# Router logits token by token, one layer-norm chain for three groups, the combine-weight copy on ACT, and an attention loop written out

## The chip, the cores and the metric

The kernel runs on one core of a Trainium2 chip. The metric is the time of one execution on the device, in microseconds. All six layers of the network stand in one program, and nothing of the input is computed ahead on the host; the host only lays arrays out.

## What is computed

x is 2048 tokens of 128 channels, fp32. Six layers follow one another, each with a layer norm in front and a residual behind:

```
x = x + 0.5 * ffn0(layernorm(x))    # F0a
x = x +       attn0(layernorm(x))   # A0: 16 heads of 8, causal
x = x + 0.5 * ffn0(layernorm(x))    # F0b
x = x + 0.5 * ffn1(layernorm(x))    # F1a
x = x +       attn1(layernorm(x))   # A1: one head of 128, rope, no mask
x = x + 0.5 * ffn1(layernorm(x))    # F1b

def ffn0(x):   # 8 experts of 512, all of them computed for every token
    gate = softmax(x @ w_gate.T)                      # w_gate: (8, 128)
    cw = gate kept at its two largest, else 0
    return sum_e cw[:, e] * (gelu(x @ W1[e] + b1[e]) @ W2[e] + b2[e])

def ffn1(x):   # 16 experts of 128 and a shared one
    scores = sigmoid(x @ gate_w.T)                    # gate_w: (16, 128)
    cw = 2.826 * scores kept at the 8 largest of scores + bias, over their sum
    y = sum_e cw[:, e] * ((silu(x @ g[e].T) * (x @ u[e].T)) @ d[e].T)
    return y + the shared expert, with weight 1
```

## The kernel before

Every fp32 product is made of three fp32r matmuls on a high and a low half (`split3`): the high half is a rounded copy, made by ACT, the low half the rest, made by DVE. So each operand costs an ACT and a DVE instruction of 128x512 (or 1024) elements.

Tokens are handled in four groups (g 0 to 3) of 512, each of four tiles of 128. A layer needs, for each group, a **prelude**: the statistics of the layer norm (`pre_dve_stats`: four bn_stats, four bn_aggr, then a chain of 12 instructions on 128x4 elements that makes the inverse root by Newton steps, each waiting for the one before), `pre_dve_normalise` (four tensor_scalar into `xn`), four transposes on PE, `xT_hi` on ACT, `xT_lo` on DVE. A feed-forward layer goes on with the router: logits with the gate as stationary operand, each gate column repeated 16 or 8 times to fill 128 columns (`pre_pe_logits`), a copy of 128x512 to SBUF on ACT (`pre_act_logits`, tile lgT), four transposes back to tokens (`pre_pe_route`), an exp on ACT (`route0_act`, `route1_act`; it needs a table load before and one after), the choice of the experts in nine or ten steps on DVE (`route0_dve_a`, `route0_dve_b`, `route1_dve`; the last step writes cwpad), four transposes of cwpad on PE (`pre_pe_cw`) and the copy to cwT on DVE (`pre_dve_cw`). SP then stores cwT to DRAM and spreads its rows over the partitions (cwb0, cwb1a, cwb1b).

The order of all engines is written out by hand. A prelude is a Python generator, and the main loop of the group before it takes it on by `go_on(prelude, steps)` at places given in tables: in F0 by `steps` in `f0_dve` and by the expert numbers in `f0_pe` and `f0_act`, in F1 by PE_STEPS, ACT_STEPS, DVE_STEPS and NEXT_DVE. An entry `12: (2, 2, 1)` in DVE's tables means: at expert 12 take two steps before hs_lo, two between hs_lo and hs, one after hs. In groups 0 and 1 of F1 NEXT_DVE takes on the prelude after the next as well.

The main loop of F0 (`f0_pe`, `f0_act`, `f0_dve`): for each of 8 experts PE makes four times three matmuls up and four times three down, ACT gelu and h_hi, DVE h_lo (two a expert) and the scaling and sum with cwb0. The main loop of F1 (`f1_pe`, `f1_act`, `f1_dve`, `f1_pool`): for each of 17 experts PE makes gate, up, and the down of four experts before, three matmuls each; ACT silu (sg) and hs_hi; POOL multiplies sg by the weights (sgw); DVE makes hs = sgw x up and hs_lo. PE's gate of expert e waits for the silu of expert e - 2, its up for hs of expert e - 3 (`f1_pe`).

The engines have one queue each, in order. Group 3 of a layer takes on the first prelude of the next one (`next_dve`; before an attention that is `start_dve`, 45 steps, and `f1_dve_finish` makes what is left of them in one go). In A0, `a0_steps` places the prelude of F0b (steps P0 to P4) among the blocks of attention, and gives PSUM banks in turn. In A1, units of 256 queries are handled; unit 0 stands alone, units 1 to 5 are a hardware loop (`a1_units`), units 6 and 7 take the prelude of F1b along.

## Time and profile before

| | us |
|---|---|
| median of three runs | 1585.5 |
| lowest and highest of them | 1584.0, 1588.7 |
| profiled execution | 1583.9 |
| its span, first to last instruction | 1581.8 |

Mean granted TensorE clock of the span: 0.952. Busy time in the span: PE 1430.7 us (90%), DVE 1146.5 (72%), ACT 955.0 (60%), POOL 414.3 (26%).

The stages of that execution, by the first instructions of each main loop: opening 0 to 24 us, F0a 24 to 240, A0 240 to 806, F0b 806 to 1009, F1a 1009 to 1206, A1 1206 to 1390, F1b 1390 to 1582.

How to read it: the clock is given as a share of full speed, 1.0 being 2.4 GHz and 0.5 being 1.2 GHz. In the timeline a row gives its start, its length and in brackets how long the engine sat idle before it and whose end released it. Consecutive instructions on an engine overlap a little at their ends, so the length of a row is more than what it adds to a queue; start to start is the better measure. Times of groups of instructions are means over their shapes unless the shapes are kept apart.

### The profile page before, as it was taken

To read this page: it belongs to the slowest core of one execution; us is meant where nothing else is said; L and a number is where in the kernel's file an instruction comes from. 1 tells how busy PE (TensorE), PEld (TensorE's weight loads), DVE (VectorE), ACT (ScalarE), POOL (GpSimd) and SP (SyncE) were. 2 spreads that over 40 slices of the span, in tenths; PEclk is the share of its full clock that TensorE was granted. 3 is DMA by queue.
4 is the path that set the end of the run, shared out by engine and by line. 5 is a ranking of instruction groups with operands and counts; after the bars stand their busy time and mean duration, and the time that the engine had idled before them with its cause. 6 is when DMAs were issued, how large, how long until landed. Compare 5 with 4: busy or idle time off the path is not lost.

```text
span 1581.8 us, 21577 instructions
## 1 busy us (share of the span) xinstructions
PE 1430.7 (90%) x7100; PEld 1016.6 (64%) x7100; DVE 1146.5 (72%) x2685; ACT 955.0 (60%) x1645; POOL 414.3 (26%) x536
## 2 busy tenths in 40 slices
...
DMA packets 23944, 67.99 MB, mean 43 GB/s; under 512 B 2592, under 2 KB 13088, under 8 KB 19552
## 3 DMA queue, kind: packets, MB, share of 16 engines
...
## 4 chain that ended last, share of the span: by engine, by line
PE 64%; DVE 20%; ACT 7%; issue 6%; POOL 2%; DMA 0%; DVEq 0%; ACTq 0%; POOLq 0%
PE ps L459 11%; PE ps L460 10%; PE ps L461 10%; PE ps L1186 9%; PE ps L1204 8%; PE ps L1167 8%; DVE hs L946 4%; ACT hs_hi L888 3%; DVE hs_lo L919 2%; DVE h_lo L744 2%; DVE xn L435 1%; PE ps L1597 1%; ACT prob L1289 1%; DVE ps L1314 1%; DVE mx L1317 1%
## 5 line engine op out<-in xcount | busy, mean ns | idle before, releaser
L1289 ACT ACTIVATE prob<-ps 128x512 f32<-128x512 f32 (+3 forms) x640 | 300.0, 538 | 131.0 <-PE ps L1204 128.3
L1317 DVE TENSOR_REDUCE mx<-ps 128x1 f32<-128x384 f32 (+2 forms) x384 | 220.0, 602 | 64.1 <-PE ps L1186 64.0
L1186 PE MATMUL ps<-kT_m,qT_m 128*128 128x512 f32 (+3 forms) x640 | 220.0, 425 | 5.5 <-POOL qT_m L1388 1.9
L733 ACT ACTIVATE h<-ps,b1T 128x512 f32<-128x512 f32 x256 | 165.9, 683 | 73.4 <-PE ps L461 43.0
L1186 PEld LDWEIGHTS ps<-kT_m,qT_m 128*128 128x128 f32 x640 | 116.8, 198 | 126.8 <-DVE mx L1317 58.2
L744 DVE TENSOR_TENSOR h_lo<-h,h_hi 128x1024 fp32r<-128x1024 f32 x128 | 159.4, 1251 | 39.6 <-ACT h_hi L738 39.1
L919 DVE TENSOR_TENSOR hs_lo<-hs,hs_hi 128x512 fp32r<-128x512 f32 x136 | 123.9, 911 | 82.0 <-ACT hs_hi L888 81.0
L1314 DVE CUSTOM_DVE_ANT_0 ps<-ps,maskw 128x512 f32<-128x512 f32 (+3 forms) x256 | 155.9, 625 | 36.7 <-PE ps L1186 36.3
L843 POOL TENSOR_TENSOR sgw<-sg,cwb1a 128x512 f32<-128x512 f32 x64 | 85.2, 1332 | 305.4 <-ACT sg L905 287.5
L888 ACT ACTIVATE hs_hi<-hs 128x512 fp32r<-128x512 f32 x136 | 85.7, 630 | 120.1 <-DVE hs L946 120.0
L1167 PE MATMUL ps<-prob,vq 128*32 128x512 f32 (+3 forms) x1280 | 150.1, 541 | 1.4 <-POOL prob L1378 1.2
L738 ACT ACTIVATE h_hi<-h 128x1024 fp32r<-128x1024 f32 x128 | 135.8, 1061 | 4.1
L1204 PE MATMUL ps<-qT_b,xT_hi 128*128 128x512 f32 (+3 forms) x384 | 122.4, 391 | 3.9 <-ACT prob L1289 3.5
L905 ACT ACTIVATE sg<-ps 128x512 f32<-128x512 f32 x136 | 80.7, 593 | 69.3 <-PE ps L461 65.8
L459 PE MATMUL ps<-xT_hi,M 128*128 128x512 f32 x272 | 115.8, 426 | 6.5 <-DVE hs L946 5.5
L459 PE MATMUL ps<-h_hi,W 128*128 128x512 f32 x256 | 103.7, 405 | 12.4 <-DVE h_lo L744 12.3
L461 PE MATMUL ps<-xT_hi,M 128*128 128x512 f32 x272 | 111.5, 410 | 0.0
L460 PE MATMUL ps<-xT_lo,M 128*128 128x512 f32 x272 | 111.5, 410 | 0.0
L459 PE MATMUL ps<-xT_hi,W 128*128 128x512 f32 x256 | 108.0, 422 | 0.8 <-DVE x L1342 0.8
L843 POOL TENSOR_TENSOR sgw<-sg,cwb1b 128x512 f32<-128x512 f32 x64 | 84.7, 1327 | 84.5 <-ACT sg L905 74.8
L460 PE MATMUL ps<-xT_lo,W 128*128 128x512 f32 x256 | 102.8, 401 | 0.0
L461 PE MATMUL ps<-xT_hi,W 128*128 128x512 f32 x256 | 102.6, 401 | 0.0
...
## 6 DMA issues: line engine op xcount, KB each, us to landing
...
```

The source lines that it names most:

```text
L459: nc.tensor.matmul(o, w_hi, m_hi, start=start, stop=False)
L460: nc.tensor.matmul(o, w_hi, m_lo, start=False, stop=False)
L461: return nc.tensor.matmul(o, w_lo, m_hi, start=False, stop=stop)
L733: nc.scalar.activation(h[:, c, :], ps[:, c, :], ACT.Gelu, bias=b1T[:, e * CH + c:e * CH + c + 1]).then_inc(h_done, 1)
L744: nc.vector.tensor_tensor(h_lo[:, slot:slot + 2, :], h[:, 2 * pair:2 * pair + 2, :], h_hi[:, slot:slot + 2, :], ALU.subtract).then_inc(h_l ...
L843: nc.gpsimd.tensor_tensor(sgw[:, j % 2, :], sg[:, (j + 1) % 3, :], cwb1[q % 2][:, j % CW1, :], ALU.mult).then_inc(sgw_done, 1)
L1167: last = nc.tensor.matmul(ps[32 * hd:32 * hd + 32, 7, jd * P:], vq[:, kt, 9 * hd:9 * hd + 32], prob[:, (u % 2) * 4 + hd, jd * P:], start=k ...
L1186: nc.tensor.matmul(o, qT_m[:, g % 2, hd, t * P:(t + 1) * P], kT_m[:, k0:k1], start=True, stop=True).then_inc(mx_ps, 1)
L1204: nc.tensor.matmul(ps[:, 4 + i % 3, jd * P:], keys, queries[:, jd * P:], start=True, stop=True).then_inc(s0_ps, 1)
L1289: nc.scalar.activation(prob[:, (u % 2) * 4 + hd, jd * P:], ps[:, 4 + i % 3, jd * P:], ACT.Exp, scale=SCALE0).then_inc(exp0_done, 1)
L1314: nc.vector.tensor_tensor_reduce(out=ps[:, bank, 0:w], in0=ps[:, bank, 0:w], in1=maskw[:, GW - w:], scale=1.0, scalar=NEG, op0=ALU.add, op ...
L1317: nc.vector.tensor_reduce(out=mx0[:, g % 2, t, hd, c:c + 1], in_=ps[:, bank, 0:w], axis=AX.X, op=ALU.max).then_inc(mx_done, 1)
```

## The change

1. **Logits token by token.** The normalised tokens (xT_hi, xT_lo) are now the stationary operand and the gate, 8 or 16 columns wide, the moving one: three matmuls for each of four tiles, 12 in all. They come out with tokens on partitions, so the copy lgT and the transposes back are gone, and a prelude has three steps on PE instead of four. The gates are no longer widened to 128 columns.
2. **Layer norm's small chain for groups 1 to 3 at once** (`batch_dve_stats`): in group 0 of each feed-forward layer 12 bn_stats, 12 bn_aggr and one chain of 12 instructions on 128x12; groups 1 and 2 then only have the normalise for the next one. Before, each of them had statistics and a chain of its own.
3. **The copy to cwT on ACT** (`pre_act_cw`) for groups 1 to 3 of the F1 layers.
4. **Other places for the steps**, by new tables. In F1, groups 1 and 2: exp at expert 5 rather than 7, routing on DVE at experts 6 to 9 rather than 7 to 9, PE's transposes of cwpad at 11 rather than 10. In group 0: logits at 9 rather than 8, transposes of cwpad at 13 as before, one routing step before hs_lo of expert 11. In F0, PE's transposes of cwpad at expert 6 rather than 7.
5. **A1's loop over units 1 to 5 is written out**, and steps of F1b's prelude in units 6 and 7 are fewer by one on PE and on ACT.

The core of the diff:

```diff
-        bst = sb("bst", [P, GT, 6])
-        mv = sb("mv", [P, GT, 2])
-        nt = sb("nt", [P, 4, GT])
+        bst = sb("bst", [P, 3 * GT, 6])
+        mv = sb("mv", [P, 3 * GT, 2])
+        nt = sb("nt", [P, 4, 3 * GT])
...
-        gate_hi = [sb(f"gate{i}_hi", [P, P], F32R) for i in range(2)]
-        gate_lo = [sb(f"gate{i}_lo", [P, P], F32R) for i in range(2)]
+        gate_hi = [sb(f"gate{i}_hi", [P, e], F32R) for i, e in enumerate((E0, E1))]
+        gate_lo = [sb(f"gate{i}_lo", [P, e], F32R) for i, e in enumerate((E0, E1))]
...
+        def batch_dve_stats(dve, n, layer, xsem, xcount):
+
+            wait(dve, xsem, xcount)
+            base = layer * LNB
+            m = (GROUPS - 1) * GT
+            for t in range(m):
+                nc.vector.bn_stats(bst[:, t, :], x[:, GT + t:GT + t + 1, :]).then_inc(lnb_step, 1)
+                if t % GT == GT - 1:
+                    yield
+            wait_apart(dve, ln_step, n * LN, dve_turn)
+            wait_apart(dve, lnb_step, base + m, dve_turn)
+            for t in range(m):
+                nc.vector.bn_aggr(mv[:, t, :], bst[:, t, :]).then_inc(lnb_step, 1)
+                if t % GT == GT - 1:
+                    yield
             v, y, a, b = (nt[:, i, :] for i in range(4))
...
+            yield from inverse_root(dve, lnb_step, base + 2 * m, v, y, a, b, mv[:, :, 1])
...
         def pre_pe_logits(pe, n, g, kind, bank=7):
             pe.wait_ge(xT_done, n + 1)
-            split3(pe, ps[:, bank, :], gate_hi[kind][:], gate_lo[kind][:], xT_hi[:, ds(g * GW, GW)], xT_lo[:, ds(g * GW, GW)]).then_inc(lgT_ps, 1)
-
-        def pre_act_logits(act, r, bank=7, lg=lgT):
-            act.wait_ge(lgT_ps, r + 1)
-            wait(act, lg_ps, r)
-            nc.scalar.activation(lg[:], ps[:, bank, :], ACT.Copy).then_inc(lgT_done, 1)
-
-        def pre_pe_route(pe, r, bank=7, lg=lgT):
-            pe.wait_ge(lgT_done, r + 1)
+            e = (E0, E1)[kind]
             for t in range(GT):
-                last = nc.tensor.transpose(ps[:, bank, t * P:(t + 1) * P], lg[:, t * P:(t + 1) * P], identf[:])
+                w = slice(g * GW + t * P, g * GW + (t + 1) * P)
+                last = split3(pe, ps[:, bank, t * e:(t + 1) * e], xT_hi[:, w], xT_lo[:, w], gate_hi[kind][:], gate_lo[kind][:])
             last.then_inc(lg_ps, 1)
...
+        def pre_act_cw(act, r, g):
+            act.wait_ge(cw_ps, r + 1)
+            nc.scalar.activation(cwT[:, g, :], ps[:, 7, :], ACT.Copy).then_inc(cwT_done, 1)
...
+        def inner_dve(dve, n, r, g, kind, layer, xsem, xcount):
+
+            if g == 1:
+                yield from batch_dve_stats(dve, n, layer, xsem, xcount)
+            pre_dve_normalise(dve, n, g, layer)
+            yield
+            yield from routed_dve(dve, n, r, g, kind, bool(kind))
...
-        PE_STEPS = ({6: 1, 8: 1, 10: 1, 13: 1}, {0: 1, 3: 1, 6: 1, 10: 1}, {0: 1, 3: 1, 6: 1, 10: 1}, {6: 1, 8: 1, 10: 1, 13: 1})
-        ACT_STEPS = ({7: 1, 9: 1, 11: 1}, {1: 1, 4: 1, 7: 1}, {1: 1, 4: 1, 7: 1}, {7: 1, 9: 1, 11: 1})
-        EARLY_DVE = {0: (2, 2, 1), 1: (2, 2, 1), 2: (1, 1, 1), 3: (1, 1, 0), 7: (0, 0, 1), 11: (0, 2, 2), 12: (2, 2, 1), 14: (0, 0, 1)}
-        NEXT_DVE = {12: (1, 1, 1), 13: (1, 1, 1), 14: (1, 1, 1), 15: (1, 1, 1), 16: (1, 1, 1)}
-        LATE_DVE = {1: (0, 0, 1), 7: (0, 1, 2), 8: (1, 1, 1), 9: (1, 1, 1), 11: (0, 0, 1)}
-        DVE_STEPS = (EARLY_DVE, LATE_DVE, LATE_DVE, EARLY_DVE)
+        PE_STEPS = ({6: 1, 9: 1, 13: 1}, {0: 1, 3: 1, 11: 1}, {0: 1, 3: 1, 11: 1}, {5: 1})
+        ACT_STEPS = ({7: 1, 11: 1, 14: 1}, {1: 1, 5: 1, 12: 1}, {1: 1, 5: 1, 12: 1}, {6: 1})
+        DVE_STEPS = ({0: (2, 2, 2), 1: (2, 2, 2), 2: (2, 2, 2), 3: (1, 0, 0), 7: (0, 0, 1), 11: (1, 1, 2), 12: (1, 2, 2)},
+                     {1: (0, 0, 1), 6: (0, 1, 1), 7: (1, 1, 1), 8: (1, 1, 1), 9: (1, 0, 0)},
+                     {1: (0, 0, 1), 6: (0, 1, 1), 7: (1, 1, 1), 8: (1, 1, 1), 9: (1, 0, 0)},
+                     {0: (1, 1, 1), 1: (1, 1, 1), 2: (1, 1, 1), 3: (1, 1, 1), 4: (1, 1, 1), 7: (0, 0, 1), 9: (1, 1, 1), 10: (1, 1, 1), 11: (1, 1, 1), 12: (1, 1, 1), 13: (1, 1, 1)})
+        NEXT_DVE = {15: (0, 0, 1)}
...
-                if e in (2, 3, 4, 7):
+                if e in (2, 3, 6):
                     go_on(prelude)
...
+        F0_FIRST = ((3, 3, 3, 3), (3, 3, 1, 0), (0, 0, 0, 1), (0, 0, 0, 2), (0, 0, 0, 1), (2, 2, 1, 1), (0, 0, 0, 1), (0, 0, 0, 0))
+        F0_INNER = ((1, 0, 0, 0), (0, 0, 0, 0), (0, 0, 0, 1), (0, 0, 0, 2), (0, 0, 0, 1), (2, 2, 1, 1), (0, 0, 0, 1), (0, 0, 0, 0))
+        F0_LAST = ((2, 2, 2, 3), (3, 3, 0, 0), (0, 0, 0, 1), (0, 0, 0, 0), (0, 0, 1, 2), (2, 2, 1, 1), (0, 0, 0, 1), (0, 0, 0, 0))
...
-                steps = ((2, 2, 2, 3), (3, 3, 0, 0), (0, 0, 0, 1), (0, 0, 0, 0), (0, 0, 0, 2), (0, 0, 3, 4), (0, 0, 0, 1), (0, 0, 0, 0))[e]
+                steps = (F0_FIRST, F0_INNER, F0_INNER, F0_LAST)[g][e]
...
+                if e == 0:
+                    pe.wait_ge(cwT_done, r + 1)
                 go_on(prelude, PE_STEPS[g].get(e, 0))
...
         def a1_units(eng, unit, prelude):
             unit(eng, 0, True, False)
-            with eng.Fori(1, UNITS - 2) as r:
+            for r in range(1, UNITS - 2):
                 unit(eng, r, False, False)
```

## Rows read from the trace of the kernel before

**Rows 1.** Table by stage, F1a and F1b: stretch, length, busy PE PEld DVE ACT POOL, clock.
```profile
1009.00:1206.00 197.00, 167.12 (x698) 129.96 (x698) 153.80 (x344) 94.51 (x158) 86.79 (x66) 0.94 0.23 84
...
1390.00:1576.00 186.00, 159.30 (x662) 124.44 (x660) 137.52 (x265) 92.50 (x154) 85.00 (x64) 0.94 0.22 80
```

**Rows 2.** PE's waits in F1a, F1b, F0a: releaser, us in total, times, longest.
```profile
PE ps L535 <- DVE cwpad L579: 15.3, 3, 7.1
...
PE ps L535 <- DVE cwpad L579: 16.3, 3, 6.8
...
PE ps L459 <- DVE h_lo L744: 6.6, 3, 5.1
```

**Rows 3.** Timeline of DVE: first hs of four groups of F1; the last residual.
```profile
1012.22 0.69 DVE L946 TENSOR_TENSOR hs<-sg,ps 128x512 f32<-128x512 f32 x1
...
1064.84 0.69 DVE L946 TENSOR_TENSOR hs<-sg,ps 128x512 f32<-128x512 f32 x1
...
1159.54 0.69 DVE L946 TENSOR_TENSOR hs<-sg,ps 128x512 f32<-128x512 f32 x1
...
1537.20 0.69 DVE L946 TENSOR_TENSOR hs<-sg,ps 128x512 f32<-128x512 f32 x1
...
1575.61 0.69 DVE L923 SCALAR_TENSOR_TENSOR x<-ps,x 128x512 f32<-128x512 f32 x1 [2.40 <-PE ps L856]
```

**Rows 4.** Timeline of DVE, undisturbed experts of F1a's group 0.
```profile
1024.38 0.68 DVE L946 TENSOR_TENSOR hs<-sgw,ps 128x512 f32<-128x512 f32 x1
1025.76 0.69 DVE L919 TENSOR_TENSOR hs_lo<-hs,hs_hi 128x512 fp32r<-128x512 f32 x1 [0.70 <-ACT hs_hi L888]
1026.37 0.68 DVE L946 TENSOR_TENSOR hs<-sgw,ps 128x512 f32<-128x512 f32 x1
```

**Rows 5.** F1a's group 2: timelines of PE and DVE, table of one stretch behind.
```profile
1138.37 1.11 PE L535 MATMUL ps<-identf,cwpad 128*128 128x128 f32 x4 [4.10 <-DVE cwpad L579]
...
1138.30:1144.00 5.70, 5.63 (x16) 4.56 (x17) 3.36 (x6) 1.13 (x3) 1.28 (x1) 0.50 0.01 3
...
1136.99 0.66 DVE L946 TENSOR_TENSOR hs<-sgw,ps 128x512 f32<-128x512 f32 x1
...
1138.95 0.68 DVE L946 TENSOR_TENSOR hs<-sgw,ps 128x512 f32<-128x512 f32 x1
...
1143.31 0.68 DVE L946 TENSOR_TENSOR hs<-sgw,ps 128x512 f32<-128x512 f32 x1
```

**Rows 6.** F1a's groups of instructions by form (busy us, mean ns); one of A1's timeline.
```profile
L421 DVE TENSOR_TENSOR nt<-nt 128x4 f32<-128x4 f32 x18 | 6.3, 348 | 0.3
...
L552 DVE TENSOR_SCALAR r_sc<-r_ex 128x64 f32<-128x64 f32 x3 | 3.8, 1279 | 0.0
...
L540 DVE COPY cwT<-ps 128x512 f32<-128x512 f32 x3 | 2.0, 677 | 0.0
...
1359.78 0.19 DVE L552 TENSOR_SCALAR r_sc<-r_ex 128x64 f32<-128x64 f32 x1
```

**Rows 7.** Timeline of DVE where POOL is idle: F0b's first group, F1a's end.
```profile
813.15 0.86 DVE L402 BATCH_NORM_STATS2 bst<-x 128x6 f32<-128x128 f32 x4
814.16 0.38 DVE L406 BATCH_NORM_AGGREGATE mv<-bst 128x2 f32<-128x6 f32 x4
...
1201.20 0.16 DVE L427 SCALAR_TENSOR_TENSOR nt<-nt 128x4 f32<-128x4 f32 x1
1201.40 1.11 DVE L435 TENSOR_SCALAR xn<-x,mv,nt 128x128 f32<-128x128 f32 x4
```

**Rows 8.** Timeline of the opening: the logits' copy and transposes.
```profile
16.25 0.60 ACT L470 ACTIVATE lgT<-ps 128x512 f32<-128x512 f32 x1 [2.46 <-PE ps L461]
...
16.90 1.11 PE L475 MATMUL ps<-identf,lgT 128*128 128x128 f32 x4 [0.69 <-ACT lgT L470]
```

**Rows 9.** Timeline of PE: small matmuls in F0a; the turn of A1's loop.
```profile
55.33 0.61 PE L979 MATMUL ps<-a0up,a0raw 64*128 64x12 f32 x4
...
1266.49 0.19 PEld L459 LDWEIGHTS ps<-k_hi,q_hi 128*128 128x128 f32 x1 [0.16 <-issue]
```

More of the change, by code:

```diff
@@ L433, in pre_dve_normalise @@
+        def pre_dve_normalise(dve, n, g, layer=None):
+            t0 = 0
+            if layer is None:
+                dve.wait_ge(ln_step, n * LN + 20)
+            else:
+                t0 = (g - 1) * GT
+                dve.wait_ge(lnb_step, layer * LNB + LNB)
             wait(dve, xn_ps, n)
             for t in range(GT):
-                nc.vector.tensor_scalar(xn[:, t, :], x[:, ds(g * GT + t, 1), :], mv[:, t, 0:1], y[:, t:t + 1],
-                                        ALU.subtract, ALU.mult).then_inc(ln_step, 1)
+                nc.vector.tensor_scalar(xn[:, t, :], x[:, ds(g * GT + t, 1), :], mv[:, t0 + t, 0:1], nt[:, 1, t0 + t:t0 + t + 1],
+                                        ALU.subtract, ALU.mult).then_inc(ln_step, LN - 3 if layer is not None and t == 0 else 1)
@@ L694, in f0_pe_back, with f0_pe @@
             last.then_inc(y0t_ps, 1)
-        def f0_pe(pe, g, u, n, first, split, prelude, weights=None):
+        def f0_pe(pe, g, u, n, r, first, split, prelude, weights=None):
             pe.wait_ge(xT_done, n + 1)
```

113 lines of the change are left out of this document (53 added, 60 removed).

## Prediction

> **What bounds the kernel now.** I read the table by stage first. It gives two layers of the second kind (F1a 1009 to 1206 us, F1b 1390 to 1576) in which PE is busy 167 and 159 us of 197 and 186 at a mean clock of 0.94 [rows 1]. The chain of work that ended last is made of PE for the most part, so what can be had is the time in which PE waits or runs at half clock. PE's waits tell where that is: in each F1 layer 15.3 and 16.3 us in three waits for one line, the DVE instruction that writes cwpad, the longest 7.1 us; in F0a only 6.6 us in three waits for h_lo [rows 2]. F0 is dense. F1 is where the change has to act.
>
> How much an F1 group could give: group 0 of F1a takes 1064.84 - 1012.22 = 52.6 us, groups 1 and 2 together 94.7, and the last group of F1b, which carries no prelude at all, 1575.61 - 1537.20 = 38.4 with its tail [rows 3]. Take some 2.5 of tail off (an estimate) and add some 3 us that PE needs for a prelude: 38.9. Group 0 lies 13.7 us over that and groups 1 and 2 8.4 each, some 30 us a layer.
>
> The steady loop shows who sets the pace: hs to hs is 1.99 us, and in it DVE does hs (0.68) and hs_lo (0.69) and waits 0.70 for ACT's hs_hi [rows 4]. PE's nine matmuls take about 2.11: the 35.9 us of the last group by 17 experts. So DVE has 0.7 us per expert for nothing, **after hs and before hs_lo**; an instruction between hs_lo and hs lengthens the loop. This tells which of the moved steps cost.
>
> **F1: the wait for cwpad, groups 1 and 2.** In group 2 PE has waited 4.10 us when cwpad comes, then runs 5.7 us at clock 0.50, 1.2 GHz, the lower of its two levels, busy for 5.63 [rows 5]. The change puts the transposes of cwpad one expert later (10 to 11) and has the routing done before hs_lo of expert 8. PE's next work would then be held by hs of experts 8 and 9 alone, the latter begun at 1136.99. That frees PE for all but about 0.6 of the 4.1 us, and half of 5.63, 2.8 us, is what the low clock cost: upper end 3.5 + 2.8 = 6.3. But DVE sets the pace behind it: hs of expert 10 began at 1138.95, that of 11 at 1143.31 [rows 5]; at 1.99 it could be 1140.95, so the lower end is 2.4, less 0.6 if the copy of the weights, now on ACT ahead of the silu of expert 12, shows. I take 3.0, nearer the lower end, since DVE is only 0.12 us per expert quicker than PE and can't catch up. Group 1 also loses the next group's chain, 15 steps in experts 12 to 16, five of them between hs_lo and hs: 1.0 (0.5 to 3). Group 1: **-4.0**, group 2: **-3.0**.
>
> **F1: group 0.** Three terms. (a) The 7.1 us wait. The first routing step (1.28 us beside POOL, 0.19 in A1 where POOL is idle [rows 6]) moves into DVE's wait for ACT's two table loads; bn_stats, bn_aggr (1.25) and two small steps of the next group go from between routing steps. I take 3.8 (2 to 7, the whole wait). (b) The logits move from expert 8 to 9 and the copy of the logits on ACT (0.60 [rows 8]) goes, where the silu of expert 9 stands behind it: 2.0 (0.6 to 3.9). The copy of cwT, 0.68 on DVE [rows 6], fell into the free gap, so moving it to ACT gains nothing there; it stands in the place that the logits' copy leaves. (c) The batch. Twelve bn_stats instead of four ahead of the first hs and hs_lo: 8 x 0.86/4 + 8 x 0.38/4 = 2.5 us more DVE work [rows 7]; I count 1.3 on the path, since half falls in gaps. The 18 small steps of expert 0 to 2 stand where 14 stood. In all 3.8 + 2.0 + 1.0 (its own share of the chain of group 1) - 1.3 = **-5.5**.
>
> **The small chain.** Twelve instructions for groups 1 to 3 at once in place of 36. An instruction on 128x12 elements should cost as one on 128x4, 0.16 alone [rows 7], since the first routing step, on 128x64, takes 0.19 alone; beside POOL the mean of 18 of them is 0.348, twice the bare time [rows 6]. 24 x 0.3 = 7.2 us of DVE work go in each F1 layer, but they are the means by which the terms above come, not a further sum. In F1 an instruction that meets POOL's multiply waits for it: 1.279 against 0.19. The Trainium skill, page "SBUF — State Buffer", section "Who interferes with whom", has it that a DVE instruction with two SBUF inputs or in a two-port mode and a GpSimd instruction that reads SBUF lock each other out for a whole instruction; by that rule the wide instruction waits once where three waited, and the price does not grow with width. The same rule says that the eight extra statistics, with one input each, add no locks if they run outside such a mode; by it the batch costs its bare time even beside POOL.
>
> **F1a's end.** The start of A1 that runs in group 3 gets 31 of its 45 steps done instead of 26, so the five left over (three small ones and a normalise of 1.11 [rows 7]) leave the stretch in which DVE works alone before A1's first instructions: 3 x 0.2 + 1.1 + 0.2 = -1.9; and one step instead of two at the group's front: -1.0. F1a in all 5.5 + 4.0 + 3.0 + 1.9 + 1.0 = **-15.4**, F1b **-12.5**.
>
> **Logits token by token.** Per group PE drops four transposes (1.11 at half clock [rows 8], so 0.6 at full) and three wide matmuls (a third of 2.11), and does 12 with 8 or 16 columns, each with its own load of 128 columns. The trace has no such f32r matmul. Four f32 ones of 12 columns took 0.61, at most 0.15 each [rows 9]: 12 x 0.12 to 0.15 = 1.4 to 1.8 against 1.3. I take 1.4: +0.1 in each of 16 groups, of which the 8 in F0, where PE has no slack, count: +0.8 (-0.8 to +4, if a load costs as much as a bare transpose does or more). In the opening all is exposed: 0.60 (ACT) + 1.11 (PE) go, nine matmuls at half clock come (+1.3), and four instructions on the gates shrink from 128 to 8 and 16 columns (0.4, an estimate): **-0.9** with 0.1 for the handover between engines.
>
> **F0.** The batch stands ahead of the second h_lo of group 0: 2.5 us later. Against it the normalise now comes after the fourth h_lo. In F0b that may hold PE's first down projection by 1.5, in F0a, where POOL's splitting makes all slow, the two cancel: **+1.5** (0 to +5). The cw transposes at expert 6 rather than 7 cost nothing; DVE's old wait for them was covered by PE's own dense work. A0: one copy less on ACT, -0.3.
>
> **A1 written out.** PE's only idle time at a loop's end is 0.16 us, with "issue" as its cause [rows 9]; five turns: -0.8. The Trainium skill, page "Runtime: NRT & Kernel Launch", section "Instruction fetch mechanics", says that a taken branch out of the fetched window stalls the engine until the fetch is there; here the row shows hardly any. If written out code had to be fetched late instead, it would show as issue time: 0 to +1 each. In units 6 and 7 the copy and transposes of the logits go from A1: -0.4. **-1.2**.
>
> **Sum.** -15.4 - 12.5 - 0.9 + 0.8 + 1.5 - 0.3 - 1.2 = -28.0. The profiled execution took 1583.9 (span 1581.8 and 2.1 around it), 1.6 below the median of the three runs (1585.5). 1583.9 - 28.0 = 1555.9; put against the median, 1557. I forecast **1556.5**.
>
> **Rivals.**
> 1. *DVE stays the bound in F1.* The wait for cwpad turns into waits for hs. For it: 1.99 against 2.11 leaves no room, and every DVE step is slower beside POOL. Against it: the 4.36 us from hs of expert 10 to that of 11 [rows 5] are PE's doing. Then only the lower ends count: 2 x (1.8 + 1.8 + 2 - 1.3 + 0.6) = 9.8 and 2.9 at F1a's end: about -13, 1571. Chance 0.22.
> 2. *All waits and the half clock behind them go.* 15.3 + 16.3 of waits, less 0.6 each in six, and half clock of 2.8 each in six: 28 + 17 = 45, with the terms outside F1 cancelling: 1539. For it: nothing else is named that held PE there. Chance 0.10.
> 3. *Slower: the batch starves PE.* Its place is expert 0 and 1 of group 0 of all four layers. Price: 2.5 us of wait, 2.8 more if PE then falls to the lower clock, and some more beside POOL: 4 x 6 = 24, plus 6 silu held 0.6 to 1.3 by the cwT copy on ACT = 6; less rival 1's 13 gives +15 to +17, 1600. It decides from where the second h_lo and the first hs come later than PE's run ahead, which in F0a it is already. Chance 0.05.
> 4. *The change does not do what it says*: the three waits stay since DVE's routing is as late as before (table loads and POOL unchanged), and one expert later means no slack as PE is freed by the same hs. Within 3 us of 1584. Chance 0.07.
>
> **How the numbers follow.** Forecast 0.56, whose own range is 1547 to 1566. With rivals 1 and 2 partly in, the range that should hold it 8 times in 10 is 1542 to 1575. About 0.3% (4.8 us) is what can be told from no change. Faster by more: 0.56 + 0.22 + 0.10 = 0.88; within: 0.07; slower: 0.05.
>
> **What would show it.** Right: PE's waits for cwpad under 7 us a layer; clock in F1 0.97 or more; groups of F1a near 47, 43 and 44 us; DVE's nt line with 24 fewer instructions a layer; A1's turn at 16.9. Wrong: PE waiting as long for hs or xT_lo; ACT idle ahead of the cwT copy with a silu behind it for more than 1 us; PE idle ahead of h_lo in group 0 of F0b for more than 2 us; 12 logits matmuls taking more than 1.8 us.

## The result, and the profile after

The changed kernel takes **1541.16 us** (median of 4 runs, 1539.36 to 1542.82) against 1585.84 (1584.01 to 1588.66) for the kernel before beside it: ratio 0.9717, 95% interval 0.9698 to 0.9735, so 44.7 us less. The profiled execution spans 1537.2 us against 1581.8. The forecast was 1556.5 with a range of 1542 to 1575: the sign is right, the size is 15 us short, and the time lies 0.8 us below the range.

The table by stage, F1a and F1b of the changed kernel (columns as in [rows 1]):

```profile
1009.00:1186.00 177.00, 162.44 (x713) 127.47 (x710) 138.41 (x322) 92.74 (x158) 87.92 (x66) 0.97 0.26 93
1367.00:1532.00 165.00, 152.78 (x678) 120.44 (x676) 118.66 (x240) 90.65 (x154) 86.25 (x64) 0.99 0.25 90
```

The two layers are 20 and 21 us shorter than in [rows 1], the clock went from 0.94 to 0.97 and 0.99. PE's waits in the same two stretches (the three longest of F1a, the two longest of F1b):

```profile
PE ps L552 <- DVE cwpad L600: 5.1, 1, 5.1
PE ps L483 <- DVE hs L984: 2.6, 3, 1.4
PE ps L483 <- DVE hs_lo L957: 2.0, 2, 1.0
...
PE ps L552 <- DVE cwpad L600: 5.3, 1, 5.3
PE ps L483 <- DVE hs L984: 2.7, 3, 1.5
```

Columns: releaser, us in total, times, longest. Where there were three waits for cwpad a layer [rows 2] there is one, in group 0. The groups' first hs and the last residual, on the timeline of DVE (they answer to [rows 3]):

```profile
1012.96 0.65 DVE L984 TENSOR_TENSOR hs<-sg,ps 128x512 f32<-128x512 f32 x1
...
1060.17 0.69 DVE L984 TENSOR_TENSOR hs<-sg,ps 128x512 f32<-128x512 f32 x1
...
1099.35 0.69 DVE L984 TENSOR_TENSOR hs<-sg,ps 128x512 f32<-128x512 f32 x1
...
1137.93 0.65 DVE L984 TENSOR_TENSOR hs<-sg,ps 128x512 f32<-128x512 f32 x1
...
1368.13 0.65 DVE L984 TENSOR_TENSOR hs<-sg,ps 128x512 f32<-128x512 f32 x1
...
1415.08 0.69 DVE L984 TENSOR_TENSOR hs<-sg,ps 128x512 f32<-128x512 f32 x1
...
1454.41 0.69 DVE L984 TENSOR_TENSOR hs<-sg,ps 128x512 f32<-128x512 f32 x1
...
1492.92 0.69 DVE L984 TENSOR_TENSOR hs<-sg,ps 128x512 f32<-128x512 f32 x1
...
1531.02 0.69 DVE L961 SCALAR_TENSOR_TENSOR x<-ps,x 128x512 f32<-128x512 f32 x1 [2.40 <-PE ps L892]
```

The differences between these marks tell where all of it lies. The kernel before has its groups at 1012.22, 1064.84, 1159.54 and 1537.20 [rows 3], and at:

```profile
1111.52 0.69 DVE L946 TENSOR_TENSOR hs<-sg,ps 128x512 f32<-128x512 f32 x1
...
1389.75 0.69 DVE L946 TENSOR_TENSOR hs<-sg,ps 128x512 f32<-128x512 f32 x1
...
1442.68 0.69 DVE L946 TENSOR_TENSOR hs<-sg,ps 128x512 f32<-128x512 f32 x1
...
1490.40 0.69 DVE L946 TENSOR_TENSOR hs<-sg,ps 128x512 f32<-128x512 f32 x1
```

| stretch, us | before | after | difference | forecast |
|---|---|---|---|---|
| all ahead of F1a's first hs | 1012.2 | 1013.0 | +0.7 | +1.1 |
| F1a group 0 | 52.6 | 47.2 | -5.4 | -5.5 |
| F1a group 1 | 46.7 | 39.2 | **-7.5** | -4.0 |
| F1a group 2 | 48.0 | 38.6 | **-9.4** | -3.0 |
| F1a group 3 and A1 | 230.2 | 230.2 | 0.0 | -4.1 |
| F1b group 0 | 52.9 | 47.0 | -6.0 | -5.5 |
| F1b group 1 | 47.7 | 39.3 | **-8.4** | -4.0 |
| F1b group 2 | 46.8 | 38.5 | **-8.3** | -3.0 |
| F1b group 3 | 38.4 | 38.1 | -0.3 | 0 |

The four inner groups (1 and 2 of both layers) fell from 189.2 us to 155.6: -33.6 where the forecast had -14. That is the question for the runs. This sum is also the best gauge: in a second profile of the changed kernel it is 155.63, while the stretch of F1a's group 3 and A1 moves between 226.9 and 232.7 in kernels that differ little or not at all there.

### The profile page after: what moved, and what is told of

Its sections match the earlier page's. It is cut to its first block, busy times and chain, and to the rows that moved or that the text cites. A ratio compares the mean times of both kernels' runs of the same rounds, so it can differ in the third digit from the quotient of the medians.

```text
span 1537.2 us, 21371 instructions
## 1 busy us (share of the span) xinstructions
PE 1419.2 (92%) x7180; PEld 1013.0 (66%) x7180; DVE 1100.9 (72%) x2583; ACT 944.1 (61%) x1635; POOL 417.6 (27%) x536
## 4 chain that ended last, share of the span: by engine, by line
PE 65%; DVE 20%; ACT 7%; issue 6%; POOL 1%; DMA 0%; DVEq 0%; ACTq 0%; POOLq 0%; SPq 0%
PE ps L483 12%; PE ps L485 11%; PE ps L484 11%; PE ps L1241 9%; PE ps L1204 9%; PE ps L1223 8%; DVE hs L984 4%; ACT hs_hi L926 3%; DVE hs_lo L957 2%; DVE ps L1347 2%; DVE mx L1350 2%; ACT prob L1324 1%; PE ps L1631 1%; DVE h_lo L776 1%; DVE xn L459 1%
## 5 line engine op out<-in xcount | busy, mean ns | idle before, releaser
L957 DVE TENSOR_TENSOR hs_lo<-hs,hs_hi 128x512 fp32r<-128x512 f32 x136 | 112.4, 826 | 75.5 <-ACT hs_hi L926 74.6
L483 PE MATMUL ps<-xT_hi,M 128*128 128x512 f32 x272 | 112.0, 412 | 7.3 <-DVE hs L984 5.3
L483 PE MATMUL ps<-h_hi,W 128*128 128x512 f32 x256 | 103.0, 402 | 10.6 <-DVE h_lo L776 10.6
L484 PE MATMUL ps<-xT_lo,M 128*128 128x512 f32 x272 | 108.3, 398 | 0.0
L485 PE MATMUL ps<-xT_hi,M 128*128 128x512 f32 x272 | 108.2, 398 | 0.0
L485 PE MATMUL ps<-h_hi,W 128*128 128x512 f32 x256 | 100.6, 393 | 0.0
## 6 DMA issues: line engine op xcount, KB each, us to landing
a0raw<-in_a0down SPq DMA_DIRECT2D x1, 1536.0 KB, 10.8
```

The lines of the kernel that those rows point to most:

```text
L483: nc.tensor.matmul(o, w_hi, m_hi, start=start, stop=False)
L484: nc.tensor.matmul(o, w_hi, m_lo, start=False, stop=False)
L485: return nc.tensor.matmul(o, w_lo, m_hi, start=False, stop=stop)
```

## The experiments

Three theories of the missing 20 us stood at the start: P, the changed kernel puts PE's own step behind cwpad later; R, it begins the routing earlier; B, the batch takes load from DVE. Theories D and L came after the first four runs and are told there.

Each ratio stands against the kernel before on the same chip, which takes 1580.8 to 1585.8 us from one set of runs to the next, so two runs of different sets are better compared by their ratios than by their medians. "Inner sum" is the sum of the four inner groups in the profile of that run. In the step tables a number is the expert.

| run | ratio, 95% interval | median | inner sum |
|---|---|---|---|
| before | 1 | 1585.8 | 189.2 |
| changed | 0.9717 (0.9698 to 0.9735) | 1541.2 | 155.6 |
| route_late | 0.9807 (0.9784 to 0.9829) | 1554.2 | 165.2 |
| cw_at_10 | 0.9733 (0.9711 to 0.9755) | 1540.8 | 155.6 |
| both_back | 0.9870 (0.9850 to 0.9890) | 1564.6 | 178.8 |
| before_cw_11 | 0.9896 (0.9876 to 0.9916) | 1567.4 | 175.9 |
| exp7_route8 | 0.9736 (0.9708 to 0.9765) | 1540.5 | 157.0 |
| exp5_route5 | 0.9796 (0.9767 to 0.9826) | 1549.9 | 162.5 |
| before_spaced | 0.9854 (0.9836 to 0.9873) | 1562.9 | 164.1 |
| f1_no_batch | 0.9779 (0.9750 to 0.9808) | 1547.2 | 163.5 |
| chain_earlier | 0.9743 (0.9712 to 0.9773) | 1542.6 | 158.9 |
| cwT_on_dve | 0.9701 (0.9670 to 0.9733) | 1536.0 | 154.6 |
| changed, again | 0.9712 (0.9691 to 0.9734) | 1539.6 | 155.6 |
| cwT_on_dve, again | 0.9699 (0.9685 to 0.9712) | 1536.7 | 154.6 |
| wide_logits | 0.9727 (0.9711 to 0.9744) | 1539.9 | 155.1 |
| a1_loop | 0.9745 (0.9725 to 0.9764) | 1541.6 | 155.7 |
| g0_spaced | 0.9736 (0.9720 to 0.9752) | 1540.3 | 155.6 |
| spaced_cwT_dve | 0.9701 (0.9673 to 0.9728) | 1536.5 | 154.6 |
| g0_exp10 | 0.9703 (0.9688 to 0.9718) | 1537.2 | 154.5 |

### Which of the moved steps of groups 1 and 2 counts

**route_late**, the changed kernel with:

```diff
-ACT_STEPS groups 1, 2: {1: 1, 5: 1, 12: 1}
+ACT_STEPS groups 1, 2: {1: 1, 7: 1, 12: 1}
-DVE_STEPS groups 1, 2: {1: (0, 0, 1), 6: (0, 1, 1), 7: (1, 1, 1), 8: (1, 1, 1), 9: (1, 0, 0)}
+DVE_STEPS groups 1, 2: {1: (0, 0, 1), 7: (0, 1, 2), 8: (1, 1, 1), 9: (1, 1, 1)}
```

> The changed kernel with one thing put back in groups 1 and 2 of both F1 layers: ACT's exp at expert 7 instead of 5 and DVE's nine routing steps at experts 7 to 9 instead of 6 to 9 (none ahead of expert 7's own work). PE's transposes of cwpad stay at expert 11, the cwT copy at 12. Theory P (the gain of groups 1 and 2, 33.6 us in four groups, is PE no longer held by cwpad, and that comes from PE's own step being an expert later): cwpad is still there in time, groups stay within 1 us of 39.2 and 38.6, time 1541 to 1545. Theory R (it is the routing, begun earlier, that lets PE go): PE waits 2 to 4 us for cwpad again, groups near 43, time 1555 to 1560. Theory B (the batch of the small chain freed DVE): as P, no change.

13 us slower by the medians and 14 by the ratios, 9.6 of them in the inner groups: theory P falls for the changed kernel. The time is near R's range, but the wait that R named is not there: in groups 1 and 2 of F1a PE waits 1.1 us for cwpad and 3.6 for hs. What the late routing does to hs is taken up below.

**cw_at_10**, the changed kernel with:

```diff
-PE_STEPS groups 1, 2: {0: 1, 3: 1, 11: 1}
+PE_STEPS groups 1, 2: {0: 1, 3: 1, 10: 1}
```

> The changed kernel with PE's transposes of cwpad at expert 10 instead of 11 in groups 1 and 2 of both F1 layers; exp, routing and the cwT copy on ACT stay where they are. Theory P (PE's own step one expert later is what counts): PE waits 2 to 4 us for cwpad again and then runs at half clock, time 1553 to 1559. Theory R (the earlier exp and routing are what counts): cwpad is written about two experts ahead, no wait, 1540 to 1543. Theory B (the batch): no change either.

No difference that can be told (the intervals overlap). With the routing as early as in the changed kernel PE's own step need not have moved.

**both_back**, the changed kernel with both edits:

> The changed kernel with both put back in groups 1 and 2 of the F1 layers: exp at 7, routing at experts 7 to 9, PE's transposes of cwpad at 10. Theories P and R: the wait for cwpad (about 4 us) and the half clock behind it come back in four groups, 4.4 us each by the gaps between hs at experts 10 to 12 (before 3.4, 3.9, 3.4; after 2.0, 2.3, 2.0): 1556 to 1562. Theory B: the batch has taken the five chain steps between hs_lo and hs away and DVE has caught up, so the wait is 1 us or less: 1541 to 1545.

1564.6, 3 us above the range of P and R, inner sum +23.2. PE's waits from group 1's start to group 3's in that run:

```profile
PE ps L552 <- DVE cwpad L600: 9.6, 2, 5.5
PE ps L483 <- DVE hs L984: 0.8, 2, 0.4
```

The wait is back, as long as before: with the second layer 17.8 us in the four inner groups, and 17.7 in the kernel before. So PE's later step is worth 13.6 us of inner sum by itself (178.8 - 165.2) and nothing beside the earlier routing; the earlier routing is worth all 23.2 (178.8 - 155.6) by itself and 9.6 beside the later step. They cure the same wait, so their worth depends on which is counted first.

**before_cw_11**, the kernel before with:

```diff
-PE_STEPS groups 1, 2: {0: 1, 3: 1, 6: 1, 10: 1};  LATE_DVE: 11: (0, 0, 1)
+PE_STEPS groups 1, 2: {0: 1, 3: 1, 6: 1, 11: 1};  LATE_DVE: 12: (0, 0, 1)
```

> The kernel before with one thing moved: in groups 1 and 2 of the F1 layers PE's transposes of cwpad at expert 11 instead of 10 and DVE's copy of cwT at 12 instead of 11. Routing, chain, logits stay as before. Theory P: the 4.1 us wait and the half clock behind it go in four groups, 14 to 18 us: 1568 to 1572. Theory R: a wait of about 2 us stays, less than half goes: 1578 to 1583. Theory B: 3 us or less, since the 15 chain steps at experts 12 to 16 still fill DVE: 1583 to 1586.

16.4 us less, 13.3 of them in the inner groups, 3.3 a group on average (1.5 to 4.5). It is nearest to what P foretold, so in the kernel before, where the routing is late, PE's step one expert later does act by itself; a wait of 1.1 for cwpad is left in each group. That is the term that the forecast priced at 3 to 4 a group, and it was sized rightly. It leaves 20 us of inner sum that come from something else.

### Why the late routing costs

The timeline of DVE in route_late, group 1, expert 7:

```profile
1077.30 1.46 DVE L957 TENSOR_TENSOR hs_lo<-hs,hs_hi 128x512 fp32r<-128x512 f32 x1 [1.64 <-ACT hs_hi L926]
1078.68 1.28 DVE L573 TENSOR_SCALAR r_sc<-r_ex 128x64 f32<-128x64 f32 x1
1079.88 0.67 DVE L984 TENSOR_TENSOR hs<-sgw,ps 128x512 f32<-128x512 f32 x1
```

and that of POOL in the same stretch:

```profile
1076.91 2.99 POOL L879 TENSOR_TENSOR sgw<-sg,cwb1b 128x512 f32<-128x512 f32 x2 [3.00 <-ACT sg L943]
```

ACT's two table loads stand ahead of it:

```profile
1073.32 1.28 ACT L568 ACT_TABLE_LOAD   x1
...
1074.85 1.28 ACT L943 ACT_TABLE_LOAD   x1
```

Exp and the next silu each need one, POOL runs dry for 3.0 us, and then has two multiplies back to back. hs_lo and the first routing step, r_sc, both fall under them: 1.46 and 1.28 instead of 0.69 and 0.19, and hs, on which all engines hang, comes 5.5 us after the last. In the changed kernel, DVE from expert 5 on:

```profile
1071.73 1.55 DVE L957 TENSOR_TENSOR hs_lo<-hs,hs_hi 128x512 fp32r<-128x512 f32 x1 [1.92 <-ACT hs_hi L926]
1073.20 0.68 DVE L984 TENSOR_TENSOR hs<-sgw,ps 128x512 f32<-128x512 f32 x1
1074.57 0.69 DVE L957 TENSOR_TENSOR hs_lo<-hs,hs_hi 128x512 fp32r<-128x512 f32 x1 [0.70 <-ACT hs_hi L926]
1075.18 0.19 DVE L573 TENSOR_SCALAR r_sc<-r_ex 128x64 f32<-128x64 f32 x1
1075.29 0.68 DVE L984 TENSOR_TENSOR hs<-sgw,ps 128x512 f32<-128x512 f32 x1
```

and POOL:

```profile
1071.44 2.99 POOL L879 TENSOR_TENSOR sgw<-sg,cwb1b 128x512 f32<-128x512 f32 x2 [2.78 <-ACT sg L943]
1075.19 1.33 POOL L879 TENSOR_TENSOR sgw<-sg,cwb1b 128x512 f32<-128x512 f32 x1 [0.76 <-ACT sg L943]
```

Here r_sc stands one expert later, in POOL's pause: it starts at 1075.18, 0.01 ahead of POOL's next multiply, and takes 0.19. The Trainium skill, page "SBUF — State Buffer", section "Who interferes with whom", has it that DVE and GpSimd (POOL) lock each other out for a whole instruction, a DVE instruction with one SBUF input such as r_sc only in a two-port mode, and that issue order decides who waits. The trace agrees in length and order, 1.28 against 0.19 for one and the same instruction; which mode r_sc ran in no run shows.

That gave theory D, that r_sc has to stand one expert behind the exp, and its rival L, that it is the lateness of the routing that costs. Two runs part distance from place.

**exp7_route8**, the changed kernel with:

```diff
-PE 11, ACT exp 5, cwT 12, DVE {1: (0, 0, 1), 6: (0, 1, 1), 7: (1, 1, 1), 8: (1, 1, 1), 9: (1, 0, 0)}
+PE 13, ACT exp 7, cwT 14, DVE {1: (0, 0, 1), 8: (0, 1, 1), 9: (1, 1, 1), 10: (1, 1, 1), 11: (1, 0, 0)}
```

> The changed kernel with exp, routing, PE's transposes of cwpad and the cwT copy of groups 1 and 2 of the F1 layers all two experts later (exp 7, routing 8 to 11, PE 13, copy 14): late, but with the changed kernel's distance of one expert's work between exp and the first routing step. Theory D (what costs in the run with the late routing is that the first routing step stands between hs_lo and hs right behind the exp's two table loads, where it meets POOL's multiply: 1.28 us instead of 0.19 and PE runs dry): the gap of 5.5 us between hs of experts 6 and 7 shrinks to about 4, time 1541 to 1545. Theory L (it is the lateness itself, since behind expert 6 PE's lead is used up): time stays at 1550 to 1556 as in the run with the late routing (1554).

**exp5_route5**, the changed kernel with:

```diff
-DVE {1: (0, 0, 1), 6: (0, 1, 1), 7: (1, 1, 1), 8: (1, 1, 1), 9: (1, 0, 0)}
+DVE {1: (0, 0, 1), 5: (0, 1, 2), 6: (1, 1, 1), 7: (1, 1, 1)}
```

> The changed kernel with the routing of groups 1 and 2 of the F1 layers begun one slot pattern earlier (experts 5 to 7 instead of 6 to 9), so that the first routing step stands between hs_lo and hs right behind the exp, as it did before the change, but at expert 5. Exp stays at 5, PE's transposes at 11. Theory D: the gap behind the exp grows from 4.1 to 5.5 us or the one after it by 1 to 1.5, and PE waits for hs; four groups at 2.5 to 3.3 us make 1551 to 1554. Theory L: earlier is not worse, 1540 to 1543.

Two experts later at the right distance costs nothing in the time (inner sum +1.4); earlier at the wrong distance costs 6.9 us of inner sum, and the median is 9 to 10 higher. The instruction itself, in groups 1 and 2 of F1a (DVE by form; kernel before, changed, route_late, exp7_route8, exp5_route5):

```profile
L552 DVE TENSOR_SCALAR r_sc<-r_ex 128x64 f32<-128x64 f32 x2 | 2.6, 1282 | 0.0
```
```profile
L573 DVE TENSOR_SCALAR r_sc<-r_ex 128x64 f32<-128x64 f32 x2 | 0.4, 190 | 0.0
```
```profile
L573 DVE TENSOR_SCALAR r_sc<-r_ex 128x64 f32<-128x64 f32 x2 | 2.6, 1281 | 0.0
```
```profile
L573 DVE TENSOR_SCALAR r_sc<-r_ex 128x64 f32<-128x64 f32 x2 | 0.4, 190 | 0.0
```
```profile
L573 DVE TENSOR_SCALAR r_sc<-r_ex 128x64 f32<-128x64 f32 x2 | 2.6, 1283 | 0.0
```

The times are near D's two ranges (0.5 and 1.1 us below them) and far from L's, so theory L falls. But the edits change two things at once: r_sc's distance from the exp, and the spread of the nine routing steps, over four experts where the late and the early form have three. The gaps from hs to hs part them. In group 1 of F1a the gap that holds r_sc and the three behind it are 5.50, 3.03, 2.07 and 1.96 us in route_late and 4.29, 2.08, 2.31 and 2.15 in exp7_route8. So 1.2 of the 1.7 us lie where r_sc is, itself 1.1 shorter; the 0.5 behind it can be the spread's. And where r_sc is in the wrong slot (kernel before, route_late, both_back, before_cw_11, exp5_route5) one group of the four has 4.3 to 4.4 us in the second of these gaps; in the other kernels none has.

**before_spaced**, the kernel before with:

```diff
-PE {0: 1, 3: 1, 6: 1, 10: 1};  LATE_DVE = {1: (0, 0, 1), 7: (0, 1, 2), 8: (1, 1, 1), 9: (1, 1, 1), 11: (0, 0, 1)}
+PE {0: 1, 3: 1, 6: 1, 13: 1};  LATE_DVE = {1: (0, 0, 1), 8: (0, 1, 1), 9: (1, 1, 1), 10: (1, 1, 1), 11: (1, 0, 0), 14: (0, 0, 1)}
```

> The kernel before with only the steps of groups 1 and 2 of the F1 layers moved: exp stays at expert 7, routing at experts 8 to 11 (the first step one expert behind the exp) instead of 7 to 9, PE's transposes of cwpad at 13 instead of 10, DVE's copy of cwT at 14 instead of 11. Logits, chain per group, A1 and group 0 as before. Theory D with the wait for cwpad: the 16.4 us of the run with the transposes at 11, and the 13 us that the late routing costs in the changed kernel: 29 us, 1553 to 1558. Theory L (routing late is routing late, and the chain of the next group at experts 12 to 16 now has the copy among it): not under 1566.

1562.9 lies between the two: under L's 1566 and above D's 1553 to 1558. In the inner groups the cause acts as it should: 175.9 to 164.1, another -11.8, and r_sc takes 0.19. The two groups 1 give 1.7 and 1.8 of it; the two groups 2 give 2.8 and 5.5, since longer single gaps go there as well. In the whole, the 16.4 on which the expectation was built had 3.3 in it from the stretch of group 3 and A1 (226.9 in that run, 232.4 in this one, 230.2 before), which no edit touches. Adding up medians a few us apart is the likely mistake; the inner sums add up better (13.3 and 9.6 expected, 25.1 found).

### The batch

**f1_no_batch**, the changed kernel with a chain per group again in F1:

```diff
-NEXT_DVE = {15: (0, 0, 1)}
+NEXT_DVE = {12: (1, 1, 1), 13: (1, 1, 1), 14: (1, 1, 1), 15: (1, 1, 1), 16: (1, 1, 1)}
 in inner_dve:
+            if kind:
+                yield from pre_dve_norm(dve, n, g, xsem, xcount)
```

Group 0's DVE steps at experts 0 to 3 are (2, 2, 1), (2, 2, 1), (1, 1, 1), (1, 1, 0), as in the kernel before.

> The changed kernel with the batch undone in the F1 layers alone: each group has its own chain of twelve small steps again, for group 1 in experts 0 to 3 of group 0, for groups 2 and 3 in experts 12 to 16 of the group ahead, five of its steps between hs_lo and hs. F0 keeps the batch. By the prediction's terms: group 0 gets 1.3 us shorter, group 1 1 us and group 0 1 us longer by the chain of the next: within 2 us a layer, 1541 to 1546. Theory B (the batch gave most of what the forecast missed): the first gap of groups 1 and 2 goes from 2.1 back to 3.4 and the last ones to 2.7, 2.5 to 4 us in each of four groups: 1551 to 1557.

The inner sum is 7.9 us longer, about 2.0 in each group, the time some 6 by the medians and 10 by the ratios. 1547.2 lies between the two ranges: more than the forecast's terms allow, less than theory B. Group 0, which loses the eight extra statistics, is no shorter (47.8 against 47.2 in the changed kernel and 47.9 in its second profile). The stretch around group 1's start:

```profile
1053.82 1.10 DVE L459 TENSOR_SCALAR xn<-x,mv,nt 128x128 f32<-128x128 f32 x4
...
1055.07 0.63 PE L470 MATMUL ps<-identf,xn 128*128 128x128 f32 x4 [1.56 <-DVE xn L459]
```

PE waits 1.56 for the normalise, which the chain reaches at expert 16. The kernel before has it there too, and PE's wait for xn is 1.4 us in its groups. The changed kernel has it at 15.

**chain_earlier**, that kernel (f1_no_batch) with:

```diff
-NEXT_DVE = {12: (1, 1, 1), 13: (1, 1, 1), 14: (1, 1, 1), 15: (1, 1, 1), 16: (1, 1, 1)}
+NEXT_DVE = {11: (1, 1, 1), 12: (1, 1, 1), 13: (1, 1, 1), 14: (1, 1, 1), 15: (1, 1, 1)}
```

> The run without the batch in the F1 layers, with the next group's chain at experts 11 to 15 instead of 12 to 16, so that the normalise stands at expert 15 as in the changed kernel. If the place of the normalise is what counts: PE's wait for xn (1.6 us at the start of a group) goes, the first gap of a group falls from 3.4 to 2.1, five of the eight us that undoing the batch cost in groups 1 and 2 come back, 1541 to 1544. If it is the load of the small steps: the first gap or those at 11 to 15 stay long, the four groups stay near 163.5 us in sum against 155.6, 1546 to 1549.

1542.6, inner sum 158.9: 4.6 of the 7.9 are the normalise's place, 3.3 the chain's load, all in the two groups 1 (40.8 and 41.0 against 39.2 and 39.3; groups 2 are at 38.6 and 38.5). In the time this kernel can't be told from the changed one. Most of what the batch seemed to give is the place of that one step, and a chain per group can have it too.

### The other parts

**cwT_on_dve**, the changed kernel with the copy on DVE in F1:

```diff
-                pre_act_cw(act, r, g)                 (ACT, groups 0: 14, 1 and 2: 12)
+            pre_dve_cw(dve, r, g)                     (DVE, group 0: 14: (0, 0, 1), groups 1 and 2: 12: (0, 0, 1))
```

> The changed kernel with the copy of cwT back on DVE in the F1 layers (after hs of expert 12, in group 0 of expert 14) and none on ACT. By the prediction: it falls into DVE's 0.7 us wait for hs_hi and costs nothing there, and gives ACT's 0.6 back ahead of a silu: 1538 to 1542. The rival: DVE has no free gap beside POOL, 0.7 us or more in each of six groups: 1545 to 1549.

> The changed kernel as it is, beside the next run: 1539 to 1543 as before.

> The changed kernel with the copy of cwT on DVE in the F1 layers, again. If ACT's copy costs 0.3 us in each of four gaps between hs (2.3 against 2.0) and nothing else: 1 to 2 us under the changed kernel, not told apart. If it costs what the first run showed: 4 to 5 us under it, with intervals apart.

The gap between two hs at expert 12 is 2.0 instead of 2.3 in each inner group. The changed kernel there:

```profile
1085.51 0.58 ACT L557 ACTIVATE cwT<-ps 128x512 f32<-128x512 f32 x1
...
1085.98 0.59 ACT L943 ACTIVATE sg<-ps 128x512 f32<-128x512 f32 x1
...
1086.74 1.30 POOL L879 TENSOR_TENSOR sgw<-sg,cwb1a 128x512 f32<-128x512 f32 x1 [1.18 <-ACT sg L943]
```

The silu behind the copy is late by 0.5 and POOL waits 1.18 instead of 0.70. Side by side the difference of 2.9 us is not told apart (intervals overlap). But four kernels with the copy on DVE (this one twice, spaced_cwT_dve and g0_exp10) lie at 0.9699 to 0.9703 and all seven with it on ACT and an inner sum of at most 157.0 at 0.9712 to 0.9745. It is likely, not shown, that this version is 3 to 5 us better than the changed kernel, and the inner groups show 1.0 of that.

**a1_loop**, the changed kernel with `with eng.Fori(1, UNITS - 2) as r:` for the five middle units.

> The changed kernel with attention 1's five middle units in a loop again on all engines. By the prediction's step (0.16 us of issue per turn to be had): A1 0.8 us longer, 1541 to 1543. By what the trace after shows (a unit 17.02 us against 17.03 in the loop): no difference, 1540 to 1543; the units stay at 17.0. If a loop's end stalled the engines for more, a unit would take 17.5 or more and the time 1544.

One of this kernel's four executions took 2534.2 us, with no cause on record; the median of the other three is 1541.6.

Second qr of four units in a row (timeline of DVE), loop:

```profile
1255.13 0.41 DVE L1583 TENSOR_TENSOR qr<-ps,tabq 128x256 f32<-128x256 f32 x1
...
1306.36 0.41 DVE L1583 TENSOR_TENSOR qr<-ps,tabq 128x256 f32<-128x256 f32 x1
```

and the changed kernel, written out:

```profile
1255.16 0.41 DVE L1583 TENSOR_TENSOR qr<-ps,tabq 128x256 f32<-128x256 f32 x1
...
1306.21 0.41 DVE L1583 TENSOR_TENSOR qr<-ps,tabq 128x256 f32<-128x256 f32 x1
```

Three units take 51.23 in the loop and 51.05 written out: 0.06 a unit, 0.3 us for five. Other profiles repeat it: from unit to unit it is 16.92 to 17.03 us in five profiles of the written out form and 17.03 to 17.17 in four with the loop, the kernel before among them. The forecast's 0.16 of issue is no loss: PE's weight loads show 0.2 of it five times in the changed kernel too.

**wide_logits**, the changed kernel with the old way to the logits inside F1 (gates 128 wide, lgT copied by ACT at expert 4 or 10, four transposes, exp where it was).

> The changed kernel with the old way to the logits in the groups inside the F1 layers (six of 16): gate columns repeated to 128 wide, three wide matmuls, a copy of 0.6 us on ACT, four transposes; exp stays at expert 5 and 11, so the copy and the transposes stand at experts 4 and 10. The opening also has two small instructions more on the gates. By the prediction PE's work is the same within 0.1 us a group (12 narrow matmuls at 0.11 us each, 1.25 us, in the trace after) and ACT's copy lengthens the stretch before the exp by up to 0.6: 1541 to 1545. The rival: the copy and the later logits bring back what the change gained in groups 1 and 2, 2 us and more a group: 1553 or more.

No difference in time, inner sum 0.5 shorter. The timeline of PE for the new way (F0a's first group; the first two and the last of twelve, and what follows):

```profile
114.95 0.17 PE L483 MATMUL ps<-gate_hi,xT_hi 128*128 128x8 f32 x1
114.97 0.25 PE L484 MATMUL ps<-gate_lo,xT_hi 128*128 128x8 f32 x1
...
116.09 0.25 PE L485 MATMUL ps<-gate_hi,xT_lo 128*128 128x8 f32 x1
116.20 0.48 PE L483 MATMUL ps<-xT_hi,W 128*128 128x512 f32 x1
```

Twelve in 1.25 us, 0.11 from one to the next, although the lines have them last 0.25 each: 1.25 is the price, 12 x 0.25 is not.

**g0_spaced**, the changed kernel with group 0 as PE {5, 7, 13}, ACT {6, 9, 14}, DVE {..., 6: (0, 0, 1), 10: (0, 1, 1), 11: (1, 1, 1), 12: (1, 1, 1), 13: (1, 0, 0)}; **spaced_cwT_dve** adds cwT_on_dve; **g0_exp10** is cwT_on_dve with PE {5, 8, 13}, ACT {6, 10} and DVE {..., 6: (0, 0, 1), 11: (0, 1, 1), 12: (1, 2, 2), 13: (1, 1, 0), 14: (0, 0, 1)}.

> The changed kernel with group 0 of both F1 layers given the pattern of groups 1 and 2: transposes of xn at expert 5, logits at 7, exp at 9, routing from 10 (first step behind hs_lo of the expert after the exp) to 13 instead of all nine steps at 11 and 12; PE's transposes of cwpad stay at 13. Theory D: the 5 us wait for cwpad and the 5.0 and 4.2 us gaps become the 3 us that groups 1 and 2 lose behind their exp; group 0 goes from 47.2 to 42 or 43: 1531 to 1534. Theory L (group 0 is late because of its logits, and cwpad is still late): PE waits 2 us or more for cwpad, 1537 to 1540.

> The run with group 0 spaced and, with it, the copy of cwT on DVE as in the run that had it there (after hs of expert 12, in group 0 of expert 14). If the two gains add up (0.3 us in each of four gaps and what group 0 saves): 1 to 4 us under the run with group 0 spaced alone, 1528 to 1532. If the copy in group 0 now stands in the way of a late DVE: no gain over it, 1531 to 1535.

> The run with cwT on DVE and, in group 0 of both F1 layers, transposes of xn at expert 5, logits at 8 (not 7), exp at 10, first routing step behind hs_lo of expert 11, the rest at 12 and 13, PE's transposes of cwpad at 13, copy at 14. Theory D: the wait for xT_lo goes (3.1 us in the run with logits at 7), that for cwpad is under 2, group 0 at 44 to 45 us: 3 to 5 us under the run before this one. If the half clock and the exp's stall only move with the step: within 1.5 us of it.

PE's waits in F1a's group 0 in g0_spaced:

```profile
PE ps L483 <- DVE xT_lo L479: 3.1, 1, 3.1
PE ps L483 <- DVE hs L984: 2.3, 2, 1.4
PE ps L552 <- DVE cwpad L600: 1.8, 1, 1.8
```

The 5.1 for cwpad became 1.8, and 3.1 for xT_lo came in its place, as logits at expert 7 are too early for the chain. Group 0 is 46.0 in F1a, 49.0 in F1b: nothing in sum. With the logits at 8 that wait is 0.8 and the one for cwpad is 4.8 again: group 0 at 47.3 and 46.8. spaced_cwT_dve is 3.7 under g0_spaced, but level with cwT_on_dve alone. All three runs miss the gains that were expected of them: spacing does not help group 0 as it did the others. What holds it is likely how much of the chain, exp and routing has to fit in between experts 3 and 13; no arrangement that was tried shortened that, and none shows that it is the cause.

## Why the forecast was right in sign and short in size

- **F1 groups 1 and 2 (the step that failed).** The forecast gave -4.0 and -3.0 in each layer, -14 in all, almost wholly from one cause, the wait for cwpad, and took a value nearer the lower end "since DVE is only 0.12 us per expert quicker than PE and can't catch up". Measured: -33.6. The forecast wanted groups near 43 and 44 us and they are 39.2 and 38.6. By single edits: the wait for cwpad with its half clock -13.3 (before_cw_11), the routing steps placed one expert behind the exp and spread over four -11.8 (before_spaced against before_cw_11), of it 1.2 in each group in the gap where r_sc gets out from under POOL's double multiply, the batch -7.9 (f1_no_batch), of it 4.6 the normalise's place and 3.3 the chain's load; 0.6 remain. (In this order, the first two counted from the kernel before and the third from the changed one; both_back shows that the first two share a wait.) The first was sized rightly. The second was read and not priced where it counts: [rows 6] has the mean of r_sc over three groups at 1279 ns, so all three stood beside POOL, yet the forecast took the 1.1 us out in group 0 alone and said for the rest that locks are "the means by which the terms above come". The third was counted as 1.0 for group 1, and the wait for xn not at all.
- **F1 group 0**: -5.5 forecast, -5.4 and -6.0 measured; 47.9 and 47.9 in the second profile, so -4.7 and -5.0. r_sc is at 0.20 there, the wait for cwpad fell from 7.1 to 5.1 and 5.3, not to 3.3, and the batch's 1.3 on the path is not seen: the group without the batch is no shorter. The terms missed a little both ways, so that the sum was met is in part luck.
- **F1a's end, group 3's front, A1 (-4.1 in all)**: nothing in this profile. The last residual of F1a does come 3.8 us earlier behind group 3's first hs (42.8 against 46.6), but DVE then waits 1.88 for PE, and A1's first unit starts 1.9 earlier. At the last unit's qr the lead is still 2.3, and it is gone by F1b's first hs, 42.2 us on (39.9 before). In the second profile of the same changed kernel this last stretch is 39.2 and the whole is 228.9, 1.3 less than before. So that loss need not come from the change, and what is left of the 4.1 stays open, except for the loop: 0.3 at most, not 0.8. The Trainium skill, page "Runtime: NRT & Kernel Launch", section "Instruction fetch mechanics", has a taken branch stall the engine when its target lies outside the fetched window. Here the loop costs 0.06 us a turn; whether the target lay outside no run shows.
- **The small chain.** An instruction on 128x12 elements costs what one on 128x4 does, 0.16 to 0.17 alone, and beside POOL's multiply a lock: two of the twelve had one (L405, and one of the three of L409). The changed kernel, F1a up to group 3, DVE by form:

```profile
L409 DVE TENSOR_TENSOR nt<-nt 128x12 f32<-128x12 f32 x3 | 1.5, 495 | 0.1
L405 DVE TENSOR_SCALAR nt<-nt 128x12 int32<-128x12 int32 x1 | 1.3, 1252 | 0.0
L415 DVE SCALAR_TENSOR_TENSOR nt<-nt 128x12 f32<-128x12 f32 x3 | 0.5, 168 | 0.1
L412 DVE SCALAR_TENSOR_TENSOR nt<-nt 128x12 f32<-128x12 f32 x3 | 0.5, 164 | 0.0
```

By the rule of the Trainium skill's page "SBUF — State Buffer", section "Who interferes with whom", the price of a lock does not grow with width. The trace agrees: the two that were held took 1252 and 1141 ns, the longest of the narrow ones in the kernel before 1289.
- **Logits, F0, opening, A0**: +1.1 forecast, +0.7 measured, and that is luck. F0b, from A0's last instruction on x to its own last residual, was forecast 1.9 longer (1.5 by the batch ahead of the second h_lo, 0.4 by the logits); it is 2.6 us shorter (806.48 to 1009.77 before, 808.73 to 1009.38 after), and 200.6 to 200.8 in every run of the changed form against 203.2 to 203.3 in the three profiles of the old one. What is ahead of F0b was forecast 0.8 shorter; it is 2.2 longer here, and moves between 804.6 and 811.8 in kernels that are alike up to there. No run parts the edits in F0, so the causes stay open. The twelve narrow matmuls are 1.25 us against the 1.4 of the forecast.
- **cwT on ACT**: it "gains nothing there", as forecast, and costs 0.26 a group besides.
- **Rivals.** The second (all waits and the half clock go, 1539, chance 0.10) has the right number and the wrong content: 5.1 and 5.3 us of cwpad's wait are still there, and 20 of the 45 us come from causes that it doesn't name. That it came out is luck. The first (DVE stays the bound) fell: PE waits for hs only 2.6 and 2.7 us a layer. So did the slower one: PE's waits for h_lo in F0b are 4.1 us, 5.7 before. The fourth fell too.
